# Two-layer routed kernel: the second layer's first expert takes its rows by one-hot products from SBUF, and TensorE gets more filler products

## The chip, the cores and the metric

The kernel runs on one core of a Trainium2 chip. The core has TensorE (products, into PSUM), VectorE, ScalarE and GpSimd, and SyncE, which only starts transfers. Each has its own instruction stream, and they meet at semaphores. The time is the device time of one execution in microseconds (us), and a kernel's time is the median of its runs.

## What is computed

1,024 tokens of 128 numbers pass two layers. The core of the reference is:

```python
# layer one: conditioned projection, then top 2 of 8 experts for each token, width 512
x = x + L0_ffn(L0_cond(x, cond_8, ...), ...)
# layer two, L1_cond: one gated block (width 256) for each batch row, then the routed part:
S = jax.nn.sigmoid(xt @ Wg).T
G, I = jax.lax.top_k(S, k)              # k = 256 tokens for each of 8 experts
ex = xt[I]
hid = gelu(einsum('ekh,ehf->ekf', ex, W1) + b1)
out = (einsum('ekf,efh->ekh', hid, W2) + b2) * G[..., None]
new_x = zeros_like(xt).at[I].add(out)
```

In layer two each expert chooses its 256 best tokens, so a token may be taken by none, one or several experts, and the results of all that took it are added.

## The kernel before

The eight token blocks of 128 are the unit of everything. All order is written by hand: each engine has one list of instructions, with semaphore waits in it.

*Layer one.* After routing, GpSimd gathers 16 blocks of sorted token copies from a DRAM table into a ring of four buffers (`gather`, L401), each once the transpose four blocks back is done. TensorE turns a block (`turn_x`, L528), and runs 23 pairs of a block and an expert through `up` (L540) and `down0` (L552); ScalarE does the activations, VectorE adds. SyncE issues the late weights of this layer behind the third transpose, and each transpose after that releases weights of layer two (L356 to L365). Ahead of the first gathered block stand 15 filler products `keep_warm(bank[3], 15)` (L526): products of ones whose result nobody reads.

*The block before the routed part of layer two* (L578 to L626) leaves the tokens in SBUF as `row[:, c]`, the 128 token numbers and then 8 scores, and copies them to the table `rows1` in DRAM.

*The threshold search.* For each expert the 256th largest score is found by six steps of a 16-way search. In a step VectorE counts how many scores reach a threshold (from the second narrow step on ScalarE counts a half of them), VectorE makes a 0/1 value of it, TensorE sums it by a product with `same` (L641), and VectorE makes the next threshold. TensorE has nothing else to do in it. Then the threshold is spread by a transpose (L644), and 23 small products (L647 to L655) count for every token its place among the 256 of each expert; VectorE makes `posi` of them.

*Slots.* For expert e, VectorE compares `loc1` with the columns (`place`, L1133), a 128x1024 one-hot in one of two buffers; TensorE sums it with `hlfv` (`find_slots`, L657, eight products), VectorE turns the sum into an index (`index`, L1139), and GpSimd gathers the 256 rows from `rows1` by it (`gather1`, L426, two DMAs of 128 rows). `hlfv` is made by ScalarE and GpSimd from `hlf1h`. Up to now TensorE does the slots of experts 0 to 3 ahead of the first `turn_xg(0)`, the others between the first experts' products.

*Experts.* For each one: `turn_xg` (transposes, L666), ScalarE's copy to `xgT`, `up1` twice (L674), ScalarE's gelu, `down_e` (L686); VectorE's `score` (L1152) adds the bias and multiplies by the gathered score. The results of experts 0 to 5 are scattered by GpSimd into planes in DRAM (`add`, L433), read back by SyncE and added by VectorE; those of experts 6 and 7 are put in place by one-hot products (`spread_out`, L696). GpSimd's order in this part is fixed: the gathers of five experts, then the scatters of expert e and the gathers of expert e+5 in turn (L444 to L450). TensorE's order stands from L707 on.

## Time and profile before

| | us |
|---|---|
| median of 3 runs | 167.22 |
| lowest and highest run | 165.81, 168.01 |
| the profiled execution, whole | 167.43 |
| its span, first to last instruction | 165.6 |
| busy: TensorE, VectorE, ScalarE, GpSimd | 139.7, 89.8, 77.8, 64.0 |

The profile is one execution. Its names for the engines are PE (TensorE), PEld (its weight loads), DVE (VectorE), ACT (ScalarE), POOL (GpSimd) and SPq (SyncE's transfers). A float32 product is shown as two matmul instructions.
### The profile page before, as it was taken

Reading aid. Unit: us, or ns where it says so; the run is one execution under the profiler, and the core shown is the slowest. Engines: PE = TensorE matmul, PEld = TensorE weight load, DVE = VectorE, ACT = ScalarE, POOL = GpSimd, SP = SyncE. Lnnn points to the kernel's source line nnn. Section 1 sums busy time; section 2 is a strip of 40 time slices with the busy share of each in tenths; the row PEclk is TensorE's granted clock in tenths of the full one; section 3 lists DMA queues with packets and bytes.
Section 4 is the critical chain, followed back from the end, with each engine's and each line's share of the span. In section 5 each row is a group of like instructions: output and inputs, shape, how many; then the busy total and the mean of one; then the engine's idle time right before and its main releaser. Section 6 shows DMA issues by size and latency. Waiting matters only on the chain.

```text
span 165.6 us, 3403 instructions
## 1 busy us (share of the span) xinstructions
PE 139.7 (84%) x1038; PEld 117.4 (71%) x1038; DVE 89.8 (54%) x301; ACT 77.8 (47%) x232; POOL 64.0 (39%) x67
## 2 busy tenths in 40 slices
PE   7999569999999999997999711499889996599991
PEld 3857259999899999843899600335689875498990
DVE  0388482466445455334798777564251394536182
ACT  1688316767676665501578654500417443324100
POOL 0000574555376454534000000017887778763000
PEclk9999965999999999999999975569999999999999
DMA  5995117999987941118019840001111354645604
GB/s 167 366 402 169 35 50 232 395 395 380 381 297 247 315 183 39 45 33 253 1 45 404 312 140 0 0 2 38 50 50 50 101 154 150 176 119 162 182 0 127
DMA packets 20595, 27.52 MB, mean 166 GB/s; under 512 B 2082, under 2 KB 14754, under 8 KB 20194
## 3 DMA queue, kind: packets, MB, share of 16 engines
q1 hardware_dynamic: 17570, 22.78, 40.2%
q0 software_dynamic: 1920, 4.00, 7.6%
q10 hardware_dynamic: 1088, 0.52, 1.1%
q8 instruction: 9, 0.15, 0.3%
q14 instruction: 8, 0.07, 0.1%
HBM read 20.71 MB, written 6.59 MB: 165 GB/s over the span
## 4 chain that ended last, share of the span: by engine, by line
PE 55%; DMA 16%; DVE 11%; POOL 6%; issue 5%; ACT 4%; ACTq 0%; DVEq 0%; POOLq 0%
PE bank L548 12%; PE bank L558 10%; DMA xs<-rows,gidx 6%; PE bank L692 5%; DMA xg<-rows,idx 5%; PE bank L702 4%; PE bank L682 3%; PE bank L592 3%; PE bank L460 3%; PE bank L662 3%; POOL xg L430 2%; POOL plane L437 2%; DMA got<-picked 2%; PE bank L601 2%; DMA rows<-c_tok 2%
## 5 line engine op out<-in xcount | busy, mean ns | idle before, releaser
L779 ACT ACTIVATE hT<-bank,w_now 128x128 f32<-128x128 f32 x92 | 26.3, 368 | 14.2 <-PE bank L548 14.2
L404 POOL DMA_INDIRECT xs<-rows,gidx x16 | 15.7, 982 | 27.8 <-DMA rows<-c_tok 17.6
L548 PE MATMUL bank<-xg,w_now 128*128 (+1 forms) x184 | 26.4, 290 | 0.0
L558 PE MATMUL bank<-w_sb,hT 128*128 (+1 forms) x184 | 25.3, 282 | 0.3 <-ACT hT L779 0.3
L548 PEld LDWEIGHTS bank<-xg,w_now 128*128 128x128 f32 x184 | 24.3, 206 | 0.3 <-issue 0.3
L558 PEld LDWEIGHTS bank<-w_sb,hT 128*128 128x128 f32 x184 | 23.2, 198 | 0.5 <-ACT hT L779 0.5
L866 ACT ACTIVATE h1T<-bank,c_sb 128x256 f32<-128x256 f32 x32 | 13.4, 471 | 19.0 <-PE bank L682 19.0
L460 PE MATMUL bank<-ones 128*128 128x512 bf16 x75 | 20.9, 422 | 1.1 <-DVE ones L901 1.1
L409 POOL DMA_INDIRECT picked<-y,sidx x16 | 15.4, 960 | 12.9 <-DVE y L1007 12.0
L430 POOL DMA_INDIRECT xg<-rows,idx x16 | 17.2, 1074 | 6.3 <-issue 3.7
L682 PE MATMUL bank<-xgT,v_sb 128*128 128x256 f32 x64 | 16.5, 383 | 0.5 <-ACT xgT L857 0.5
L1001 DVE TENSOR_TENSOR yt<-bank,b_sb 128x128 f32<-128x128 f32 x23 | 6.7, 291 | 17.5 <-PE bank L558 15.9
L692 PEld LDWEIGHTS bank<-v_sb,h1T 128*128 128x128 f32 x128 | 15.3, 192 | 1.0 <-ACT h1T L866 0.8
L692 PE MATMUL bank<-v_sb,h1T 128*128 128x128 f32 x128 | 15.9, 277 | 0.1
L437 POOL DMA_INDIRECT plane<-x_sb,idx x12 | 12.8, 1071 | 4.3 <-issue 2.7
L1156 DVE TENSOR_TENSOR yb<-bank,c2b_sb 128x128 f32<-128x128 f32 x16 | 4.7, 292 | 17.4 <-issue 11.1
L460 PEld LDWEIGHTS bank<-ones 128*128 128x128 bf16 x75 | 7.7, 110 | 8.5 <-issue 2.2
L441 POOL TENSOR_TENSOR hlfv<-hlf1h,cst 128x128 bf16<-128x128 bf16 x1 | 0.8, 777 | 31.6 <-DVE hlf1h L1132 31.6
L682 PEld LDWEIGHTS bank<-xgT,v_sb 128*128 128x128 f32 x64 | 11.0, 191 | 1.6 <-ACT xgT L857 0.7
L976 DVE COPY w_now<-w_sb 128x516 f32 (+1 forms) x23 | 11.0, 478 | 1.7 <-DVE exi L963 1.0
L1007 DVE SCALAR_TENSOR_TENSOR y<-yt,pairm,y 128x128 f32 (+1 forms) x23 | 8.1, 351 | 5.6 <-DVE yt L1001 5.3
L772 ACT ACTIVATE xg<-bank,first_sb 128x128 f32<-128x128 f32 x16 | 6.1, 380 | 5.9 <-PE bank L533 5.9
(192 smaller groups left out, 211.3 us busy)
## 6 DMA issues: line engine op xcount, KB each, us to landing
v_sb<-in_v SPq DMA_DIRECT2D x16, 256.0 KB
cw_sb<-in_cond_w SPq DMA_DIRECT2D x8, 386.5 KB
plane<-y SPq DMA_DIRECT2D x6, 512.0 KB, 5.3
w_sb<-plane SPq DMA_DIRECT2D x6, 512.0 KB, 4.1
w_sb<-in_w SPq DMA_DIRECT2D x2, 1024.0 KB, 8.2
w_sb<-in_w SPq DMA_DIRECT2D x1, 1290.0 KB, 7.2
w_sb<-in_w SPq DMA_DIRECT2D x1, 774.0 KB, 4.4
rows<-row SPq DMA_DIRECT2D x1, 544.0 KB, 3.4
```

The costliest lines, as they stand in the source:

```text
L404: pool.indirect_dma_start(out=xs[:, b % RING], out_offset=None, in_=rows0, in_offset=rows_at(gidx, b)).then_inc(gathered[b % RING], 16)
L409: pool.indirect_dma_start(out=picked, out_offset=rows_at(sidx, b), in_=y0[:, b], in_offset=None).then_inc(scattered, 16)
L430: pool.indirect_dma_start(out=xg[:, i], out_offset=None, in_=rows1, in_offset=rows_at(idx1, i)).then_inc(gathered1[e], 16)
L437: pool.indirect_dma_start(out=plane[e], out_offset=rows_at(idx1, i), in_=y1[:, e % Y1_RING, h], in_offset=None).then_inc(added[e], 16)
L460: pe.matmul(out_bank[:], ones[:], ones[:].unsqueeze(1).to_broadcast([P, 4, P]), start=True, stop=True)
L548: mm = pe.matmul(bank[2 + j % 2][:, P * f:P * f + P], w1_now[:, j % WB_RING, P * f:P * f + P], xsT[:, bass.ds((j - e) * P, P)], start=True ...
L558: mm = pe.matmul(bank[6 + j % 2][:, 0:C], hT[:, j % 2, P * f:P * f + P], w2_sb[:, bass.ds(e * (NF * C) + f * C, C)], start=(f == 0), stop= ...
L682: mm = pe.matmul(bank[2 + u % 3][:, CAP * f:CAP * f + CAP], v1_sb[:, e, P * fc:P * fc + P], xgT[:, e % 2], start=True, stop=True)
L692: mm = pe.matmul(bank[6 + h][:, 0:C], h1T[:, e % 2, f, P * h:P * h + P], v2_sb[:, e, f], start=(f == 0), stop=(f == NF - 1))
L779: ins = act.activation(hT[:, j % 2, P * f:P * f + P], bank[2 + j % 2][:, P * f:P * f + P], ACT.Relu, bias=w1_now[:, j % WB_RING, F + f:F + ...
L866: act.activation(h1T[:, e % 2, fc], bank[2 + (2 * e + h) % 3][:, CAP * f:CAP * f + CAP], ACT.Gelu, bias=c1_sb[:, e * NF + fc:e * NF + fc + ...
L976: v.tensor_copy(w1_now[:, j % WB_RING], w1_sb[:, bass.ds(e * FW, FW)]).then_inc(w1_now_ready, 1)
```

## The change

There are three parts.

*Fillers.* The 15 fillers ahead of the first gathered block become 23; five new ones stand behind the first transpose of layer one; five new ones stand in each of the five later search steps, ahead of the wait for VectorE's 0/1 value.

*The first expert's rows from SBUF.* VectorE makes `posf`, expert 0's places as float numbers, and eight one-hots `pick1h[c]` of 128x256 (token by slot) by comparing with a row of counting numbers. They lie in buffers that later hold one-hots of `spread_out`. TensorE multiplies `row[:, c]` by each and sums over c (`select_first`), which gives expert 0's rows turned already; `turn_xg(0)` falls away. Expert 0's rows are still gathered too, since `score` reads their scores; VectorE now waits for that gather ahead of the first `score`.

*Order.* `ORDER = [1, 0, 2, ...]`: slots are found, and rows gathered, first for expert 1, then for expert 0, then for the others. On TensorE only expert 1's slots stand ahead of the selection; the others are spread over the products of experts 0 to 2.

```diff
@@ -218,6 +218,7 @@
         iota_t = y0[:, NC:2 * NC].rearrange("p c d -> p (c d)")
         spread1h = [w2_sb[:, 2 * T:3 * T], w2_sb[:, 3 * T:4 * T],
                     y0[:, 2 * NC:3 * NC].rearrange("p c d -> p (c d)"), hT[:].rearrange("p r f -> p (r f)")]
+        pick1h = [spread1h[2 + c // 4][:, CAP * (c % 4):CAP * (c % 4) + CAP] for c in range(NC)]
         idx1f = sb("idx1f", [P, (E - PLANES) * NH])
         part = [(w1_sb, w2_sb)[e // 4][:, T * (e % 4):T * (e % 4) + T] for e in range(PLANES)]
         x1 = c_tok
@@ -254,6 +255,7 @@
         pg_ = sb("pg_", [P, NC, E])
         past = sb("past", [P, NC, E])
         posi = sb("posi", [P, NC * E], I16)
+        posf = sb("posf", [P, NC])
         half = sb("half", [P, NC * E], I16)
         loc1 = sb("loc1", [P, E, NC], I16)
 
@@ -307,6 +309,7 @@
         enough_ready, counted, tau_ready, tau_spread, gteq_ready, prefix1, onehot1, slots1, idx1_ready = (sem(n) for n in (
             "enough_ready", "counted", "tau_ready", "tau_spread", "gteq_ready", "prefix1", "onehot1", "slots1", "idx1_ready"))
 
+        posf_ready, pick_ready = sem("posf_ready"), sem("pick_ready")
         first_tau, rest_ready, below_ready, signs_counted = (sem(n) for n in (
             "first_tau", "rest_ready", "below_ready", "signs_counted"))
         gathered1 = [sem(f"gathered1_{e}") for e in range(E)]
@@ -319,8 +322,8 @@
         iota_ready, spread_ready, summed = sem("iota_ready"), sem("spread_ready"), sem("summed")
 
         W1_EARLY, W2_EARLY = 5, 4
-        AHEAD = 4
         GATHERS_AHEAD = 5
+        ORDER = [1, 0, *range(2, E)]
 
         block = ctx.enter_context(nc.Block())
 
@@ -424,7 +427,7 @@
                       allow_small_or_imprecise_dtypes=True).then_inc(iota_ready, 1)
 
             def gather1(e):
-                pool.wait_ge(idx1_ready, e + 1)
+                pool.wait_ge(idx1_ready, ORDER.index(e) + 1)
                 for h in range(NH):
                     i = e * NH + h
                     pool.indirect_dma_start(out=xg[:, i], out_offset=None, in_=rows1,
@@ -441,7 +444,7 @@
             pool.tensor_tensor(hlfv[:, :, :, 1], hlf1h[:].rearrange("p (c e) h -> p c e h", e=E),
                                const("cval").unsqueeze(2).unsqueeze(3).to_broadcast([P, NC, E, NH]), ALU.mult).then_inc(hlfv_ready[1], 1)
             pool.wait_ge(rows1_written, 16)
-            for e in range(GATHERS_AHEAD):
+            for e in ORDER[:GATHERS_AHEAD]:
                 gather1(e)
             pool.wait_ge(zeroed, 16 * PLANES)
             for e in range(PLANES):
@@ -523,7 +526,7 @@
                                start=(i == 0), stop=(i == K * NC - 1))
             mm.then_inc(slots, 1)
 
-            keep_warm(bank[3], 15)
+            keep_warm(bank[3], 23)
 
             def turn_x(b):
 
@@ -564,6 +567,8 @@
             for j in range(NPAIR + 2):
                 if j < NB:
                     turn_x(j)
+                if j == 0:
+                    keep_warm(bank[3], 5)
                 if 0 <= j - 1 < NPAIR:
                     up(j - 1)
                     if j < NPAIR:
@@ -637,6 +642,7 @@
                 mm = pe.matmul(bank[4][:, 0:1], same[:], coarse_enough[:, i:i + 1], start=(i == 0), stop=(i == 1))
             mm.then_inc(counted, 1)
             for s in range(1, STEPS):
+                keep_warm(bank[0], 5)
                 pe.wait_ge(enough_ready, s + 1)
                 pe.matmul(bank[4][:, 0:1], same[:], enough[:], start=True, stop=True).then_inc(counted, 1)
 
@@ -654,14 +660,22 @@
                 pe.matmul(bank[3][:, d * E:NC * E], ones[:], gteq[:, 1, 0:(NC - d) * E], start=False, stop=False)
             pe.matmul(bank[3][:, 0:NC * E], tri[:], gteq[:, 1], start=False, stop=True).then_inc(prefix1, 1)
 
-            def find_slots(e):
-                pe.wait_ge(onehot1, e + 1)
-                if e:
-                    pe.wait_ge(idx1_ready, e)
+            def find_slots(n):
+                e = ORDER[n]
+                pe.wait_ge(onehot1, n + 1)
+                if n:
+                    pe.wait_ge(idx1_ready, n)
                 for c in range(NC):
-                    mm = pe.matmul(bank[1][:, 0:2 * NH], one1[:, e % 2, :, c],
+                    mm = pe.matmul(bank[1][:, 0:2 * NH], one1[:, n % 2, :, c],
                                    hlfv[:, c, e].rearrange("p v h -> p (v h)"), start=(c == 0), stop=(c == NC - 1))
                 mm.then_inc(slots1, 1)
+
+            def select_first():
+                pe.wait_ge(row_ready, NC)
+                for c in range(NC):
+                    pe.wait_ge(pick_ready, c + 1)
+                    mm = pe.matmul(bank[0][:, 0:CAP], row[:, c, 0:C], pick1h[c], start=(c == 0), stop=(c == NC - 1))
+                mm.then_inc(xg_turned, 1)
 
             def turn_xg(e):
                 pe.wait_ge(gathered1[e], 16 * NH)
@@ -708,28 +722,29 @@
             keep_warm(bank[7], 6)
             for hlfv_part in hlfv_ready:
                 pe.wait_ge(hlfv_part, 1)
-            for e in range(AHEAD):
-                find_slots(e)
-                keep_warm(bank[7], 3)
-
-
-
-            turn_xg(0)
+            find_slots(0)
+            keep_warm(bank[7], 2)
+            select_first()
+            find_slots(1)
+            keep_warm(bank[7], 1)
             up1(0, 0)
-            find_slots(AHEAD)
+            find_slots(2)
             up1(0, 1)
-            find_slots(AHEAD + 1)
+            find_slots(3)
             turn_xg(1)
-            find_slots(AHEAD + 2)
+            find_slots(4)
             down_e(0)
             up1(1, 0)
+            find_slots(5)
             turn_xg(2)
             up1(1, 1)
-            find_slots(AHEAD + 3)
+            find_slots(6)
             for e in range(2, E):
                 if e + 1 < E:
                     turn_xg(e + 1)
                 up1(e, 0)
+                if e == 2:
+                    find_slots(E - 1)
                 down_e(e - 1)
                 up1(e, 1)
                 if e > PLANES:
@@ -1124,22 +1139,27 @@
             link(v.tensor_tensor(pg_[:], bank[2][:, 0:NC * E].rearrange("p (c e) -> p c e", e=E), gt, ALU.mult))
             v.tensor_tensor(pg_[:], pg_[:], past[:], ALU.add)
             link(v.tensor_tensor(pe_[:], bank[3][:, 0:NC * E].rearrange("p (c e) -> p c e", e=E), at, ALU.mult))
+            v.tensor_tensor(posf[:], pg_[:, :, 0], pe_[:, :, 0], ALU.add).then_inc(posf_ready, 1)
             link(v.tensor_tensor(posi[:].rearrange("p (c e) -> p c e", e=E), pg_[:], pe_[:], ALU.add))
             v.tensor_scalar(half[:], posi[:], 7, None, ALU.logical_shift_right)
             link(v.tensor_scalar(loc1[:].rearrange("p e c -> p c e"), posi[:].rearrange("p (c e) -> p c e", e=E), P - 1, None,
                                  ALU.bitwise_and))
 
             v.tensor_tensor(hlf1h[:], bc(iota[:, 0:NH], 1, NC * E), bc(half[:], 2, NH), ALU.is_equal).then_inc(hlf1h_ready, 1)
-            def place(e):
-                if e >= 2:
-                    v.wait_ge(slots1, e - 1)
-                v.tensor_tensor(one1[:, e % 2], cols1[:, :, 0:NC], bc(loc1[:, e], 1, P),
+            def place(n):
+                if n >= 2:
+                    v.wait_ge(slots1, n - 1)
+                v.tensor_tensor(one1[:, n % 2], cols1[:, :, 0:NC], bc(loc1[:, ORDER[n]], 1, P),
                                 ALU.is_equal).then_inc(onehot1, 1)
 
-            def index(e):
-                v.wait_ge(slots1, e + 1)
+            def index(n):
+                e = ORDER[n]
+                v.wait_ge(slots1, n + 1)
                 int_sum(idx1[:, NH * e:NH * e + NH],
                         bank[1][:, 0:2 * NH].rearrange("p (v h) -> p h v", v=2)).then_inc(idx1_ready, 1)
+
+            def pick(c):
+                v.tensor_scalar(pick1h[c], iota_t[:, 0:CAP], posf[:, c:c + 1], None, ALU.is_equal).then_inc(pick_ready, 1)
 
             def spread_rows():
                 v.wait_ge(idx1_ready, E)
@@ -1164,12 +1184,20 @@
                 v.wait_ge(part_in[e], 16)
                 link(v.tensor_tensor(acc, acc, part[e], ALU.add))
 
+            place(0)
+            v.wait_ge(posf_ready, 1)
+            v.wait_ge(iota_ready, 1)
+            for c in range(3):
+                pick(c)
+            index(0)
+            for c in range(3, NC):
+                pick(c)
+            place(1)
+            for n in range(1, E - 1):
+                place(n + 1)
+                index(n)
             v.wait_ge(in_c2b, 16)
-            for e in range(E - 1):
-                place(e)
-                index(e)
-
-            place(E - 1)
+            v.wait_ge(gathered1[0], 16 * NH)
             for e in range(E):
                 for h in range(NH):
                     score(e, h)
```

What stands on the engines at the places in question follows. TensorE, from the last of the running counts to the slots behind the first `up1`, before (L460 is a filler, L662 the slots, L671 the turning, L682 `up1`):

```order
L655 MATMUL bank3<-gteq,tri 128x64
L460 MATMUL bank7<-ones 128x512 x6
L662 MATMUL bank1<-hlfv,slot1h 128x4 x8
L460 MATMUL bank7<-ones 128x512 x3
...
L671 MATMUL bank0<-cst,xg 128x128 x2
L682 MATMUL bank2<-xgT,v1_sb 128x256 x2
L662 MATMUL bank1<-hlfv,slot1h 128x4 x8
```

The same place now (L463 is a filler, L669 the slots, L677 the selection, L696 `up1`):

```order
L661 MATMUL bank3<-gteq,tri 128x64
L463 MATMUL bank7<-ones 128x512 x6
L669 MATMUL bank1<-hlfv,slot1h 128x4 x8
L463 MATMUL bank7<-ones 128x512 x2
L677 MATMUL bank0<-y0,row 128x256 x4
L677 MATMUL bank0<-hT,row 128x256 x4
L669 MATMUL bank1<-hlfv,slot1h 128x4 x8
L463 MATMUL bank7<-ones 128x512
L696 MATMUL bank2<-xgT,v1_sb 128x256 x2
```

Three of four slot searches (in the rows left out above, each with three fillers) have moved behind the first expert's products, and eight products of 128x256 stand ahead of the second search.

VectorE, from the integer places to the second index, before (L1136 is `place`, L899 `index`):

```order
L1128 TENSOR_SCALAR half<-posi 128x64
L1129 TENSOR_SCALAR loc1<-posi 128x8x8
L1132 TENSOR_TENSOR hlf1h<-iota,half 128x128
L1136 TENSOR_TENSOR slot1h<-xT_sb,loc1 128x1024
L899 TENSOR_REDUCE idx1<-bank1 128x2
```

And now, from the float places on (L1152 is `place`, L1162 a pick, L914 `index`):

```order
L1142 TENSOR_TENSOR posf<-pg_,pe_ 128x8
L1143 TENSOR_TENSOR posi<-pg_,pe_ 128x64
L1144 TENSOR_SCALAR half<-posi 128x64
L1145 TENSOR_SCALAR loc1<-posi 128x8x8
L1148 TENSOR_TENSOR hlf1h<-iota,half 128x128
L1152 TENSOR_TENSOR slot1h<-xT_sb,loc1 128x1024
L1162 TENSOR_SCALAR y0<-y0,posf 128x256 x3
L914 TENSOR_REDUCE idx1<-bank1 128x2
L1162 TENSOR_SCALAR y0<-y0,posf 128x256
L1162 TENSOR_SCALAR hT<-y0,posf 128x256 x4
L1152 TENSOR_TENSOR slot1h<-xT_sb,loc1 128x1024 x2
L914 TENSOR_REDUCE idx1<-bank1 128x2
```

Three picks stand ahead of the first index, five and two one-hots ahead of the second. GpSimd's list of gathers and scatters has the same length and shape as before; only experts 0 and 1 have changed places in it.

## Rows read from the trace of the kernel before

**Rows 1.** The page, TensorE's granted clock in 40 slices of 4.14 us

```profile
PEclk9999965999999999999999975569999999999999
```

**Rows 2.** Stretches: ends, length, PE busy (instructions), granted clock, DMA share, GB/s

```profile
18.90:21.90 3.00, 0.33 (x1) 1.00 0.16 46
21.90:28.70 6.80, 6.04 (x29) 0.50 0.48 142
93.60:97.00 3.40, 1.77 (x14) 1.00 0.26 100
97.00:110.60 13.60, 5.51 (x43) 0.50 0.13 41
```

**Rows 3.** Timeline of TensorE, layer one: start, length, line, operands, idle before

```profile
15.48 3.40 PE L460 MATMUL bank<-ones 128*128 128x512 bf16 x15
20.84 0.33 PE L533 MATMUL bank<-cst,xs 128*128 128x128 f32 x1 [1.96 <-DMA xs<-rows,gidx]
22.66 0.47 PE L533 MATMUL bank<-cst,xs 128*128 128x128 f32 x1 [1.50 <-DMA xs<-rows,gidx]
```

**Rows 4.** The chain that ended last, in order of time: start, length, what

```profile
19.64 2.98 DMA xs<-rows,gidx
...
23.14 1.71 PE bank L548 x8
...
26.76 1.71 PE bank L558 x8
...
29.67 0.89 PE bank L558 x8
...
34.74 7.38 DMA xs<-rows,gidx
...
145.44 0.87 PE bank L682 x4
```

**Rows 5.** Timeline of TensorE: one search step, running counts, fillers behind them

```profile
101.68 0.18 PE L641 MATMUL bank<-enough,same 128*128 128x1 bf16 x1 [1.44 <-DVE enough L1102]
...
106.36 0.23 PE L499 MATMUL bank<-gteq,tri 128*128 128x64 bf16 x1 [0.45 <-DVE gteq L1116]
...
107.34 2.75 PE L460 MATMUL bank<-ones 128*128 128x512 bf16 x6
```

**Rows 6.** Timeline of all engines, from the first one-hot of slots to the scatters

```profile
109.18 0.68 DVE L1136 TENSOR_TENSOR slot1h<-xT_sb,loc 128x1024 bf16<-128x1024 bf16 x1
...
110.22 0.62 PE L662 MATMUL bank<-hlfv,slot1h 128*128 128x4 bf16 x8
...
110.88 0.16 DVE L899 TENSOR_REDUCE idx<-bank 128x2 int32<-128x4 f32 x1 [1.02 <-PE bank L662]
...
111.83 1.02 POOL L430 DMA_INDIRECT xg<-rows,idx  x1 [1.71 <-DVE idx L899]
...
113.16 0.95 POOL L430 DMA_INDIRECT xg<-rows,idx  x1 [0.31 <-issue]
...
114.42 1.06 POOL L430 DMA_INDIRECT xg<-rows,idx  x1 [0.30 <-DVE idx L899]
...
116.73 1.13 PE L682 MATMUL bank<-xgT,v_sb 128*128 128x256 f32 x4 [0.47 <-ACT xgT L857]
...
118.54 1.38 POOL L430 DMA_INDIRECT xg<-rows,idx  x1 [0.30 <-issue]
...
125.75 0.99 POOL L437 DMA_INDIRECT plane<-x_sb,idx  x1 [0.30 <-issue]
```

**Rows 7.** Timeline of TensorE, the turning of experts 6 and 7

```profile
139.02 0.44 PE L671 MATMUL bank<-cst,xg 128*128 128x128 f32 x2 [1.37 <-DMA xg<-rows,idx]
...
145.00 0.44 PE L671 MATMUL bank<-cst,xg 128*128 128x128 f32 x2 [2.03 <-DMA xg<-rows,idx]
```

**Rows 8.** Timeline of SyncE's queue, the late weights of layer one

```profile
25.09 0.80 SPq L331 DMA_DIRECT2D w_sb<-in_w  x2
```

**Rows 9.** Timeline, VectorE's wide comparisons and the gather over them

```profile
133.22 1.42 DVE L1149 TENSOR_SCALAR w_sb<-y,idx1f 128x1024 f32<-128x1024 f32 x2
133.44 1.39 POOL L430 DMA_INDIRECT xg<-rows,idx  x1 [0.30 <-issue]
```

## The prediction

> **What bounds the kernel now.** I read the page first, for the clock row; then the stretches by clock; then the chain that ended last, in order of time; then the timeline of each engine around the places that the diff touches; last the waits of the tail. The page's clock row [rows 1] is at full level except for two dips. The stretches say what came before each [rows 2]: TensorE was busy 0.33 of 3.0 us before the first, and then had 0.50 of its clock for 6.8 us in which it was busy 6.04 us; before the second it was busy 1.77 of 3.4 us (by the code mostly transposes), and then had 0.50 for 13.6 us. Full is 2.4 GHz, 0.50 is 1.2 GHz.
>
> The first dip lies in layer one. Fifteen fillers end at 18.9, the first gathered block comes at 20.84 after 1.96 us of idleness, the second at 22.66 [rows 3], and from there the chain runs over TensorE: groups of eight at 1.71 us, which later take 0.89 us [rows 4]. These groups, and nothing else, set the pace there. At 34.74 the chain goes over a gather that takes 7.38 us to land: the ring is four blocks deep, and four turns of two groups and a transpose are 4 x 1.9 = 7.6 us, so this gather is just on the edge.
>
> The second dip is the threshold search. Between two steps TensorE idles 1.44 us and works 0.18 [rows 5], a period of 1.62. The step is VectorE's and ScalarE's, but TensorE's small product, a transpose and the running counts (106.36 to the fillers at 107.34) are on the path, at half clock.
>
> The tail is GpSimd's. From 111.83 on it issues 16 gathers and 12 scatters in a fixed order, with 0.30 us between two of them [rows 6]; ten gathers are through when the first scatter starts at 125.75. TensorE waits 1.37 and 2.03 us for the landings of experts 6 and 7, at 139.02 and 145.00 [rows 7], and from 145.00 on it has a fixed piece of work to the end. So what moves GpSimd's queue moves the end, and what only gives TensorE its first expert sooner does not.
>
> **The change part by part.** The profiled execution took 167.43 us (span 165.6), the runs' median is 167.22; I sum against 167.43 and take 0.2 off at the end.
>
> *Front fillers.* Eight more of 0.227 us (3.40 for 15 [rows 3]) are 1.8 us: they end near 20.7, ahead of 20.84, and delay nothing; the cover is the first gather's flight, and 0.1 us is all that is left of it, so a filler more would cost its 0.23 in full. The five behind the first transpose are 1.1 us in a gap of 1.50. If they keep the clock up, three groups of 1.71 become 0.89 (2.46), the second transpose's 0.47 becomes the first one's 0.33 (0.14), and 0.3 goes from two more transposes and the group in which the clock rose: 2.9 us. Not all of it stays. The third gather, issued 1.35 behind the second, should land near 24.0 by the second's 2.98 [rows 4], where TensorE now arrives at 23.9: nothing. But the late weights are issued at 25.09 [rows 8] behind the third transpose, which comes only some 0.7 us sooner; so the loads run 0.7 sooner, TensorE 2.9 sooner, and the gather of 7.38 us shares the DMA engines with them. Bounds: 2.9 if its flight stays as it is, 0.7 if it lands only where the loads allow. Its place in the ring is paced by the transposes, not by the loads, so I go near the upper end: **2.3 us**. Behind it come pairs bound by TensorE, which keep it.
>
> *Search fillers.* Five at full clock are 1.1 us, in an idle time of 1.44: they delay nothing, with 0.3 us in hand. If the clock stays up, each of five products of 0.18 saves between 0 and 0.1 (0.05, so 0.25), the transpose 0.14 as above, the running counts about half of 0.98. VectorE and ScalarE are not touched. Bounds 0.6 and 1.1, I take **0.9 us**.
>
> *The float positions* are one small operation on VectorE, 128x8, ahead of the integer ones. The trace has none of this shape there; nothing is the lower bound, the index reduction's 0.16 [rows 6] the upper. I take **0.15 us**, on the path to the first one-hot.
>
> *Picks.* Three of 128x256 stand ahead of the first index. Two comparisons of 128x1024 took 1.42 us [rows 9], so one of 256 columns is between a quarter of 0.71, 0.18, and 0.33; I take 0.25. They start behind the one-hot that ends at 109.86 and are done at 110.6, before the index at 110.88 [rows 6]: nothing, with 0.25 in hand. That index is now expert 1's and starts the queue as before.
>
> *Selection.* TensorE does eight products of 128x256 before it looks for the next expert's slots. Two such products take 0.87 us in the chain [rows 4], so eight are 3.5 us. The first slots end at 110.84, two fillers near 111.3, the selection at 114.8, the slots of expert 0 at 115.4, its index at 115.5. GpSimd starts its third gather 0.3 us later, at 115.8, where before it started at 114.42 [rows 6]. It idles there, and everything is queued behind: eight gathers, then scatters and gathers in turn. **+1.4 us** on the landings of experts 5, 6 and 7, and on the end. By the pitch of the selection alone it is 1.2 to 1.6; it is 0.3 if the queue recovers (below).
>
> What TensorE wins is that expert 0's first layer starts at 115.5 and not at 116.73 [rows 6]. It gives this back: two more slot searches stand behind it, and at expert 5 it waits for GpSimd anyway.
>
> One gather of GpSimd that lies over the 128x1024 comparisons took 1.39 us, where 0.99 is common [rows 6, 9], so the two engines hinder each other. The Trainium skill, "SBUF — State Buffer", section "Who interferes with whom", says that VectorE in a two-port mode and GpSimd shut each other out for a whole instruction. By it the three picks would wait for GpSimd's product, which releases the slots at 110.22, and the first index would come 0.1 us later: 165.7 in place of 165.6. The trace agrees in direction; it has no pick to show the size.
>
> Sum: 167.43 - 2.3 - 0.9 + 0.15 + 1.4 = 165.8, and against the median 165.6.
>
> **The rivals.**
> *The queue recovers.* A gather took 1.38 us at 118.54 while VectorE writes one-hots, against 0.99 at 125.75 [rows 6]. If such stretches fall into GpSimd's new idle time, the shift shrinks from 1.4 to 0.3: 164.5. For it: two one-hots do move there. Against it: four stay.
> *The loads take the front back.* The gather of 7.38 us has no slack now. With 0.7 kept of 2.3: 167.2.
> *The front fillers don't hold the clock.* 2.3 lost: 167.9. Against it: behind them TensorE never idles half a us.
> *The other side: search fillers at half clock.* The clock fell at 97, and the first five fillers start only near 96.5. At half clock one takes 0.46 (2.75 for six [rows 5]); five are 2.3 us and no longer fit into 1.44: each of four steps becomes 0.85 us longer, 3.4 us, and the 0.9 is lost: 169.9, and 3.5 more if the selection runs at half clock too. It decides from the second step on. Against it: such fillers are themselves work, and from 22.66 on steady work had the clock back at 28.7; a fall that lasts one or two steps costs 0.9 to 1.7.
> The Trainium skill, "TensorE: Matmul & The Clock Gate", "Part 4: PE-mode transpose", says that a transpose does not count as busy for the clock as other products do. It speaks against the search fillers: by it the stretch before 97 is nearly idle, however full it looks, and they start too late. The trace agrees as far as the clock fell behind 1.77 us of such work in 3.4.
>
> **How the numbers follow.** My forecast 0.60, its own range 164.7 to 166.7; the queue recovers 0.15; the loads 0.12; half clock in the search 0.08; front fillers idle 0.05. The range goes from 163.9 (recovery with all of the 2.9) to 168.2, which leaves out the half-clock case and the far ends of the others. The measurement tells about 2%, 3.3 us, from no change: below 163.9 lies the low end of the recovery and a tail of the forecast, 0.12; above 170.6 more than half of the half-clock case, 0.05; the rest is 0.83.
>
> **What would show it.** In the changed profile: no dip at 22 to 28, the first groups behind the second block at 0.89; search steps still 1.6 us, at full clock; GpSimd with a gap of more than 1 us ahead of its third gather, that gather 1.4 later behind the first one than now; TensorE waiting over 0.4 us for expert 5. I am wrong in the layer-two step if that gap is there and the distance from the first gather to the end has not grown; in the front if a gather there flies over 8 us and TensorE waits for it.

## The result and the profile after

| | before | changed |
|---|---|---|
| median of 10 runs, us | 167.06 | 169.26 |
| lowest and highest | 165.81, 168.01 | 167.72, 170.74 |
| profiled execution, whole | 167.43 | 168.06 |
| its span | 165.6 | 166.3 |

The ratio is 1.0122, with a 95% interval from 1.0077 to 1.0167: the changed kernel is slower by 1.2%. I had forecast 165.6 us and a range from 163.9 to 168.2; the median lies above it. The ratios leave disturbed executions out, so they need not be the quotient of the medians.

The page's clock row, in answer to [rows 1]:

```profile
PEclk9969999999999999999999999999997899999999
```

Both dips of before are gone. There is a short one in the third slice, ahead of everything that the change touches, and one in the expert part. The stretches, in answer to [rows 2]; the last three columns are granted clock, DMA share and GB/s:

```profile
7.60:10.80 3.20, 3.20 (x5) 0.50 0.99 407
22.00:28.00 6.00, 5.23 (x36) 1.00 0.34 95
97.00:110.00 13.00, 8.60 (x63) 1.00 0.15 45
123.60:126.90 3.30, 2.17 (x24) 1.00 0.21 56
127.10:130.30 3.20, 3.20 (x17) 0.50 0.13 42
```

So the fillers did what they say: the clock is full from 22 to 28 and in the whole search. The dip at 7.6 puts off the first gathered block to 22.36 (20.84 before). The two kernels are alike there, and of the profiles shown below run 6's alone has it too.

TensorE's timeline in layer one, in answer to [rows 3]:

```profile
22.36 0.33 PE L536 MATMUL bank<-cst,xs 128*128 128x128 f32 x1 [0.32 <-DMA xs<-rows,gidx]
...
24.15 0.33 PE L536 MATMUL bank<-cst,xs 128*128 128x128 f32 x1 [0.39 <-DMA xs<-rows,gidx]
...
32.55 0.33 PE L536 MATMUL bank<-cst,xs 128*128 128x128 f32 x1 [0.93 <-DMA xs<-rows,gidx]
```

The idle 1.96 and 1.50 us became 0.32 and 0.39. But the sixth block, for which nobody waited before, now costs 0.93 us. The chain, in answer to [rows 4], goes over its gather, and no longer over the one at 34.74:

```profile
26.18 6.33 DMA xs<-rows,gidx
...
32.88 1.14 PE bank L551 x8
34.02 0.89 PE bank L561 x8
```

The search and what follows on TensorE, in answer to [rows 5]:

```profile
100.16 0.18 PE L647 MATMUL bank<-enough,same 128*128 128x1 bf16 x1 [0.33 <-DVE enough L1117]
100.20 1.24 PE L463 MATMUL bank<-ones 128*128 128x512 bf16 x5
101.77 0.18 PE L647 MATMUL bank<-enough,same 128*128 128x1 bf16 x1 [0.34 <-DVE enough L1117]
...
106.92 1.46 PE L463 MATMUL bank<-ones 128*128 128x512 bf16 x6
109.87 0.63 PE L669 MATMUL bank<-hlfv,slot1h 128*128 128x4 bf16 x8 [1.49 <-POOL hlfv L444]
```

A search step lasts 1.61 us (1.62 before), with 0.33 to 0.34 idle left. The six fillers of 2.75 us take 1.46 at full clock, and 1.49 us stand open behind them.

The routing, in answer to [rows 6], from the timeline of all engines:

```profile
108.99 0.78 POOL L444 TENSOR_TENSOR hlfv<-hlf1h,cst 128x128 bf16<-128x128 bf16 x1 [30.79 <-DVE hlf1h L1148]
109.42 1.02 DVE L1162 TENSOR_SCALAR y<-y,posf 128x256 f32<-128x256 f32 x3
...
110.54 0.16 DVE L914 TENSOR_REDUCE idx<-bank 128x2 int32<-128x4 f32 x1
...
110.79 1.89 PE L677 MATMUL bank<-y,row 128*128 128x256 f32 x8
...
111.49 1.15 POOL L433 DMA_INDIRECT xg<-rows,idx  x1 [1.72 <-DVE idx L914]
...
112.52 1.89 PE L677 MATMUL bank<-hT,row 128*128 128x256 f32 x8
...
115.32 1.15 POOL L433 DMA_INDIRECT xg<-rows,idx  x1 [1.28 <-DVE idx L914]
...
126.44 0.98 POOL L440 DMA_INDIRECT plane<-x_sb,idx  x1 [0.30 <-issue]
```

The third gather comes 3.83 us behind the first, where it was 2.59. And the waits of the tail, in answer to [rows 7]:

```profile
139.42 0.44 PE L685 MATMUL bank<-cst,xg 128*128 128x128 f32 x2 [0.31 <-DMA xg<-rows,idx]
...
145.63 0.44 PE L685 MATMUL bank<-cst,xg 128*128 128x128 f32 x2 [2.26 <-DMA xg<-rows,idx]
```

Expert 7 is turned 34.14 us behind GpSimd's first gather, where it was 33.17. TensorE does not wait for expert 5 in this profile, though the prediction has a wait of over 0.4 us for it as a sign; at full clock such waits are there, 0.77 us in run 13, but run 12, without the selection, has 1.06, so this sign tells nothing of the selection.

### The profile page after: what moved, and what is told of

Read it like the earlier page. It is cut to its first block, busy times and chain, and to the rows that moved or that the text cites. A ratio compares the mean times of both kernels' runs of the same rounds, so it can differ in the third digit from the quotient of the medians.

```text
span 166.3 us, 3501 instructions
## 1 busy us (share of the span) xinstructions
PE 147.7 (89%) x1081; PEld 121.2 (73%) x1081; DVE 91.4 (55%) x310; ACT 77.9 (47%) x232; POOL 63.8 (38%) x67
## 4 chain that ended last, share of the span: by engine, by line
PE 53%; POOL 12%; DMA 12%; DVE 8%; issue 7%; ACT 5%; DVEq 0%; ACTq 0%; POOLq 0%
PE bank L551 11%; PE bank L561 10%; POOL xg L433 5%; PE bank L716 4%; DMA xg<-rows,idx 4%; DMA xs<-rows,gidx 4%; POOL plane L440 4%; PE bank L706 3%; PE bank L696 3%; POOL xs L407 3%; PE bank L463 3%; PE bank L597 3%; PE bank L486 2%; PE bank L677 2%; PE bank L606 2%
## 5 line engine op out<-in xcount | busy, mean ns | idle before, releaser
L463 PE MATMUL bank<-ones 128*128 128x512 bf16 x104 | 26.4, 394 | 1.1 <-DVE ones L916 1.1
L561 PE MATMUL bank<-w_sb,hT 128*128 (+1 forms) x184 | 24.5, 276 | 0.4 <-ACT hT L794 0.3
L551 PE MATMUL bank<-xg,w_now 128*128 (+1 forms) x184 | 24.7, 277 | 0.0
L561 PEld LDWEIGHTS bank<-w_sb,hT 128*128 128x128 f32 x184 | 22.4, 192 | 0.8 <-ACT hT L794 0.5
L551 PEld LDWEIGHTS bank<-xg,w_now 128*128 128x128 f32 x184 | 22.3, 192 | 0.7 <-issue 0.7
L463 PEld LDWEIGHTS bank<-ones 128*128 128x128 bf16 x104 | 10.1, 104 | 10.5 <-issue 1.1
L706 PE MATMUL bank<-v_sb,h1T 128*128 128x128 f32 x128 | 17.6, 296 | 0.1
L706 PEld LDWEIGHTS bank<-v_sb,h1T 128*128 128x128 f32 x128 | 16.6, 207 | 1.2 <-ACT h1T L881 1.1
L696 PE MATMUL bank<-xgT,v_sb 128*128 128x256 f32 x64 | 16.6, 384 | 0.0
L696 PEld LDWEIGHTS bank<-xgT,v_sb 128*128 128x128 f32 x64 | 11.3, 195 | 1.0
```

The source lines that it names most:

```text
L463: pe.matmul(out_bank[:], ones[:], ones[:].unsqueeze(1).to_broadcast([P, 4, P]), start=True, stop=True)
L551: mm = pe.matmul(bank[2 + j % 2][:, P * f:P * f + P], w1_now[:, j % WB_RING, P * f:P * f + P], xsT[:, bass.ds((j - e) * P, P)], start=True ...
L561: mm = pe.matmul(bank[6 + j % 2][:, 0:C], hT[:, j % 2, P * f:P * f + P], w2_sb[:, bass.ds(e * (NF * C) + f * C, C)], start=(f == 0), stop= ...
L696: mm = pe.matmul(bank[2 + u % 3][:, CAP * f:CAP * f + CAP], v1_sb[:, e, P * fc:P * fc + P], xgT[:, e % 2], start=True, stop=True)
L706: mm = pe.matmul(bank[6 + h][:, 0:C], h1T[:, e % 2, f, P * h:P * h + P], v2_sb[:, e, f], start=(f == 0), stop=(f == NF - 1))
```

## The experiments

Fifteen runs follow, each beside the kernel before, whose median was 166.81 us beside runs 1 to 4, 167.00 beside 5 to 8, 166.57 beside 9 to 12 and 167.26 beside 13 to 15. Ratios are to before; the changed kernel's is 1.0122. "Layer one" is the time from the start of the first block's transpose to the start of the last product of `down0`: 49.1 us in before's profile and 48.1 in the changed kernel's. (Some expectations count to the end of that product, 0.3 us more.)

### The parts alone

Run 1, the front fillers alone:

```diff
-            keep_warm(bank[3], 15)
+            keep_warm(bank[3], 23)
...
                     turn_x(j)
+                if j == 0:
+                    keep_warm(bank[3], 5)
```

> The kernel before with the front fillers alone (8 more, and 5 behind the first transpose). Theory A (the loads take part of the gain back, the cost of the change is in layer two): 0.7 to 1.5 us faster than before, because in the changed profile 46.9 us lie between the first block and the end of layer one, against 47.9. Theory B (the front fillers themselves are the loss: the clock stays up, transposes and so the gathers and late loads meet, and in executions where the old dip was short anything earlier only collides): no gain or 0.5 to 2 us slower. My prediction had said 2.3 us faster.

167.17 us, ratio 1.0053 (1.0007 to 1.0099). Layer one was 48.6 us, with a wait of 0.81 us at the sixth block. So the profile has a small gain and the times have none: the interval lies wholly above 1. Theory A's gain of 0.7 us is excluded, and Theory B stands as far as no gain goes; how large the loss is can't be said.

Run 2, the search fillers alone, and run 11, the same kernel at another time:

```diff
             for s in range(1, STEPS):
+                keep_warm(bank[0], 5)
                 pe.wait_ge(enough_ready, s + 1)
```

> The kernel before with the five fillers in each of the five later search steps alone. Theory A: 0.5 us faster (the changed profile has 14.5 us from the last coarse count to the first slots, float positions included, against 15.0). Theory B (in some executions the clock falls all the same and the fillers run at half of it, or the clock that is held here falls later, in the tail): no gain, up to 1.5 us slower, and a spread between executions that is wider than before.

> The search fillers alone, the same kernel as in the second run, beside its neighbours on this chip. There it was 1.7 % slower than before, while front and search fillers together were not slower, and with 12 covering fillers it was level. If Theory K holds this comes out 0.5 to 1.7 % slower again. If it comes out level, the second run was one side of a wide spread and the search fillers are worth nothing either way.

169.05 us, ratio 1.0173 (1.0093 to 1.0253), and then 167.22 us, 1.0003 (0.9950 to 1.0055). The first number alone would have been strong evidence of a loss, and the second takes it back. The search fillers bring no gain that can be measured; whether they cost anything alone stays open.

Run 3, the selection, picks and new order without added fillers:

```diff
-            keep_warm(bank[3], 23)
+            keep_warm(bank[3], 15)
...
-                if j == 0:
-                    keep_warm(bank[3], 5)
...
-                keep_warm(bank[0], 5)
```

> The selection, the float positions, the picks and the new order, without any of the added fillers. Theory A (GpSimd's queue idles ahead of its third gather and half of it is not made up): 1.0 to 1.5 us slower than before. Theory C (the selection runs at half clock without the search fillers, as the clock came back at 110.7 only, when it has just started): 2.5 us or more slower, with eight products of 0.85 us in the profile of a late rise. If fillers carry the loss (B): within 0.5 us of before.

169.22 us, ratio 1.0100 (1.0034 to 1.0165). In its profile the clock came back only at 114.7. TensorE's and GpSimd's rows:

```profile
111.05 3.62 PE L674 MATMUL bank<-y,row 128*128 128x256 f32 x8
```

```profile
111.37 1.15 POOL L433 DMA_INDIRECT xg<-rows,idx  x1 [1.73 <-DVE idx L911]
...
117.38 1.15 POOL L433 DMA_INDIRECT xg<-rows,idx  x1 [3.46 <-DVE idx L911]
```

The first four products take 3.62 us and not 1.89, and the third gather comes 6.01 us behind the first. So without the search fillers the selection can meet the low clock, as Theory C has it; the profiled execution took 171.62 us, though, and the ratio, 1.0% or 1.7 us, is under the 2.5 us or more of that theory. The selection with its new order costs without any added filler.

Run 4, front and search fillers without the selection:

> Front and search fillers together, without the selection and the new order. If the parts add up, the sum of the first two runs; Theory A: 1.2 to 2.0 us faster. Theory B: no gain or slower, and then most of the 2.2 us of the changed kernel stands here.

167.31 us, ratio 0.9991 (0.9936 to 1.0045): level. All fillers together neither gain nor lose that can be measured, so the changed kernel's loss is not theirs: its interval, from 1.0077, lies wholly above this one. Its profile shows where the clock goes once the search is filled (length, TensorE busy, granted clock):

```profile
107.00:110.50 3.50, 1.93 (x14) 1.00 0.01 2
110.70:120.80 10.10, 9.63 (x51) 0.50 0.17 45
```

The dip has moved from the search, where TensorE had nothing to do, to the first experts.

### Layer one: which loads

Runs 5 and 6 issue the v loads (the weights `v1` and `v2` of layer two) behind the last transpose of layer one, and the load of `x` ahead of them, without and with the front fillers:

```diff
-                sp.wait_ge(x_turned, 2 * e + 2)
-                load(v1_sb[:, e], v1[:, e * F:(e + 1) * F], in_v)
-                load(v2_sb[:, e].rearrange("p f c -> p (f c)"), ...)
+            sp.wait_ge(x_turned, 2 * E)
             load(x_sb[:], x.rearrange("(c p) d -> p c d", p=P), in_x)
+            for e in range(E):
+                load(v1_sb[:, e], v1[:, e * F:(e + 1) * F], in_v)
+                load(v2_sb[:, e].rearrange("p f c -> p (f c)"), ...)
```

> The kernel before, but the 16 loads of layer two's v weights (4 MB) are issued behind the last transpose of layer one, and no longer in turn with its gathers. Theory L (the gathers of layer one are late because these loads fill the DMA engines): layer one, from the first block's transpose to its last product, 0 to 0.5 us shorter than the 49.4 of before, where only 0.22 us of such a wait stood in the profile; whole time within 0.5 us of before. Theory N (the gathers' flight has another cause): no change at all in the flights of 5 to 7 us.

> The front fillers with the same late v loads. In the first run the front fillers made layer one only 0.5 us shorter (48.9 for 49.4), with a wait of 0.81 us at the sixth block and 0.25 at a later one. Theory L: these waits shrink where the v loads cause them, and layer one takes 47.0 to 48.0 us, 1.5 to 2.4 less than before, near the 2.3 that I predicted. Theory L2 (it is the late weights of layer one itself, 1.8 MB ahead of the sixth block's gather, not the v loads): the wait at the sixth block stays, only the later ones go, 48.3 to 48.8 us. Theory N: 48.9 us again.

Without front fillers: 165.82 us, ratio 0.9903 (0.9851 to 0.9955), layer one 48.2. With them: 166.06 us, 1.0005 (0.9966 to 1.0044), layer one 47.4. The v loads do cost layer one, more than I had expected in before (1% of the whole is 1.6 us, and the profile's layer one is 0.9 us shorter). In run 6 the length is Theory L's, but the wait at the sixth block is still there, and that is Theory L2, the late weights of layer one itself:

```profile
32.77 0.33 PE L534 MATMUL bank<-cst,xs 128*128 128x128 f32 x1 [0.96 <-DMA xs<-rows,gidx]
```

Run 6 has the same late loads as run 5 and the shortest layer one so far, and yet it is level, with an interval wholly above run 5's. So these two can't both be taken at their word; what late loads and front fillers are worth has to be read from all pairs of runs (below).

### Covering the wait behind the search

Runs 7 and 10 put 12 fillers in place of 6 behind the running counts, in run 2's kernel and in the changed one:

```diff
-            keep_warm(bank[7], 6)
+            keep_warm(bank[7], 12)
             for hlfv_part in hlfv_ready:
```

> The search fillers, and 12 in place of 6 fillers ahead of the first slots. Theory K (fillers that hold the clock up are half as long, so the six behind the running counts, 2.75 us at half clock and 1.46 at full, leave TensorE idle for 1.4 us, and the clock falls just behind the search, where it costs): no dip between 100 and 125 us in the profile, 0.5 to 1.5 us faster than before, and so 1.5 to 3 us faster than the search fillers alone. Theory M (the loss of the search fillers has another source): as slow as they were, 169 us.

> The changed kernel with 12 in place of 6 fillers ahead of the first slots, so that the wait for GpSimd's product is covered at full clock too. Theory K (uncovered at full clock, this wait drops the clock behind it in some executions, in the selection or among the first experts): 0.5 to 1.5 us faster than the changed kernel and a narrower spread, 168 to 168.8. Theory M (the search fillers' loss is not there): 169.3 as before.

166.69 us, ratio 1.0008 (0.9965 to 1.0051), and 170.20 us, 1.0148 (1.0049 to 1.0247). Run 7 is below run 2, as Theory K wants, but no more than level with run 11, and so with before; a gain of 0.5 us is not there. Nor did the cover keep the clock in its profile (an execution of 170.76 us): the dip fell on the running counts and the covering fillers themselves, and the first slots came 6.05 us behind the last product of the search, 5.29 before.

```profile
109.50:112.70 3.20, 3.20 (x30) 0.50 0.01 3
```

The changed kernel's profile in run 10 has no dip in the whole stretch from 100 to 125 us:

```profile
100.00:125.00 25.00, 21.58 (x167) 1.00 0.09 23
```

and it is no faster than without the cover. So the clock's dips behind the search are real, but the changed kernel is slow without them too.

### The selection

Run 8 looks for expert 0's slots ahead of the selection:

```diff
             keep_warm(bank[7], 2)
-            select_first()
             find_slots(1)
+            select_first()
...
             index(0)
-            for c in range(3, NC):
-                pick(c)
             place(1)
-            for n in range(1, E - 1):
+            pick(3)
+            index(1)
+            for c in range(4, NC):
+                pick(c)
+            place(2)
+            for n in range(2, E - 1):
```

> The changed kernel, with expert 0's slot search ahead of the selection (picks 4 to 8 behind its index). Theory A (the selection delays the second index, GpSimd idles 1.3 us): the third gather starts 2.6 to 2.9 us behind the first, not 3.8; expert 7 lands 0.6 to 1.2 us sooner behind the first gather; 0.6 to 1.2 us faster than the changed kernel, about 168.0 to 168.6. Rival (what costs is the work of the selection on TensorE and the dips of its clock, not GpSimd's gap): the gap closes and the time stays within 0.4 us of the changed kernel's 169.3.

168.65 us, ratio 1.0143 (1.0091 to 1.0194): no better by the ratio, and the median lies between what the two theories gave. GpSimd's timeline shows why:

```profile
110.96 1.02 POOL L433 DMA_INDIRECT xg<-rows,idx  x1 [1.73 <-DVE idx L914]
112.29 0.95 POOL L433 DMA_INDIRECT xg<-rows,idx  x1 [0.30 <-issue]
113.55 1.35 POOL L433 DMA_INDIRECT xg<-rows,idx  x1 [0.30 <-issue]
115.20 0.95 POOL L433 DMA_INDIRECT xg<-rows,idx  x1 [0.30 <-issue]
119.23 1.15 POOL L433 DMA_INDIRECT xg<-rows,idx  x1 [3.09 <-DVE idx L914]
```

The gap ahead of the third gather is gone, 2.59 us as before. It stands ahead of the fifth instead, and is longer, as a dip of the clock from 112.0 to 115.5 fell on the products. At both places the queue wants its next index sooner than the selection lets it be found. So this run does not part Theory A from its rival, and runs 9 and 14 have to.

Run 9 leaves out seven of the selection's eight products, so expert 0 works on wrong rows:

```diff
-                for c in range(NC):
-                    pe.wait_ge(pick_ready, c + 1)
-                    mm = pe.matmul(bank[0][:, 0:CAP], row[:, c, 0:C], pick1h[c], start=(c == 0), stop=(c == NC - 1))
+                pe.wait_ge(pick_ready, 1)
+                mm = pe.matmul(bank[0][:, 0:CAP], row[:, 0, 0:C], pick1h[0], start=True, stop=True)
```

> The changed kernel with one of the selection's eight products (the other seven blocks are left out of the sum, so expert 0 works on wrong rows; picks, gathers and all the rest stay). Theory A (the products' 3.5 us hold up the second slot search and so GpSimd's queue): the third gather starts 2.6 us behind the first, the first scatter 13.8 to 14.2 instead of 14.95, and the whole is 1.0 to 1.6 us faster than the changed kernel, 167.7 to 168.3. Rival (the picks and the new order cost, not the products): the gap closes but the time stays at 169.3 or falls by less than 0.5.

168.28 us, ratio 1.0052 (1.0001 to 1.0103), about 1 us under the changed kernel's 169.26. Its third gather comes 2.86 us behind the first. The direction is Theory A's, but the intervals overlap, and the clock was low from 111.3 to 121.5 in its profile.

### A version without the selection, and the selection put back into it

Run 12 keeps the old order and has all fillers, the 12 covering ones and the late v loads:

> No selection and the old order; front and search fillers, 12 covering fillers, and the v loads behind layer one. If the parts add: layer one 47.7 us in place of 49.4 (front fillers with late v loads), 0.5 from the search, no cost in the tail: 1.5 to 2.5 us faster than before, ratio 0.985 to 0.991. If late v loads alone were all of it (they gave 0.990 alone): 0.988 to 0.992. If the fillers' dips come back: 0.995 or more.

165.28 us, ratio 0.9914 (0.9867 to 0.9961). Its profile has full clock throughout, so it is the place to price the rest. Run 13 puts the selection and the new order back, run 14 the same with one of the eight products (wrong rows for expert 0, as in run 9), and run 15 is run 12 without the front fillers.

> The best version so far (front, search and covering fillers, late v loads; 0.991 of before) with the selection and the new order put back. There the clock had no dip in the profile, so this prices the selection alone. Theory A (GpSimd's queue): third gather 3.8 us behind the first and not 2.6, from the first gather to the end 0.9 to 1.5 us more than the best version's, the whole 0.9 to 1.5 us slower than it, ratio to before 0.997 to 1.001. If most of the changed kernel's loss was dips: within 0.5 us of the best version.

> The same with one of the eight selection products (seven blocks left out of the sum; picks and order stay). Theory A: the gap ahead of the third gather closes, to 2.6 to 2.9 us, and 0.8 to 1.4 us of the selection's cost go. If the order (two more slot searches behind the first products) costs: the gap closes, but less than 0.5 us comes back.

> The best version without the front fillers. If they are worth what the profiles of layer one show (47.4 and 47.7 us with them and late v loads, 48.5 without): 0.7 to 1.1 us slower than the best version. If they are worth nothing in time, as the first run has it (front fillers alone: no gain): within 0.4 us of it.

| run | median us | ratio (95%) | third gather behind the first | expert 7 turned behind the first gather |
|---|---|---|---|---|
| 12, no selection | 165.28 | 0.9914 (0.9867 to 0.9961) | 2.59 | 32.62 |
| 13, with selection | 167.40 | 0.9990 (0.9930 to 1.0050) | 3.83 | 34.18 |
| 14, one product | 165.37 | 0.9892 (0.9811 to 0.9973) | 2.85 | 35.19, with a dip from 111.0 to 121.2 |
| 15, no front fillers | 164.88 | 0.9890 (0.9812 to 0.9968) | 2.59 | 32.50 |

The rows of run 12 and run 13, GpSimd's first and third gather and TensorE's turning of expert 7:

```profile
109.14 1.03 POOL L431 DMA_INDIRECT xg<-rows,idx  x1 [1.72 <-DVE idx L903]
...
111.73 1.06 POOL L431 DMA_INDIRECT xg<-rows,idx  x1 [0.30 <-DVE idx L903]
```

```profile
141.76 0.44 PE L675 MATMUL bank<-cst,xg 128*128 128x128 f32 x2 [1.28 <-DMA xg<-rows,idx]
```

```profile
110.24 1.16 POOL L434 DMA_INDIRECT xg<-rows,idx  x1 [1.72 <-DVE idx L915]
...
114.07 1.15 POOL L434 DMA_INDIRECT xg<-rows,idx  x1 [1.28 <-DVE idx L915]
```

```profile
144.42 0.44 PE L686 MATMUL bank<-cst,xg 128*128 128x128 f32 x2 [2.30 <-DMA xg<-rows,idx]
```

With the clock up in both, the selection moves expert 7 by 34.18 - 32.62 = 1.56 us, and TensorE waits for it 2.30 us in place of 1.28. The other profiles agree: without the selection expert 7 is turned 32.3 to 33.5 us behind the first gather (before and runs 1, 2, 4 to 7, 11, 12, 15), with all eight products at full clock 34.0 to 34.2 (the changed kernel, runs 10 and 13). The medians differ by 2.1 us, of which 0.7 lie in before's own medians beside them; the ratios differ by 0.8%, which is 1.3 us. The two intervals overlap a little, but three pairs of runs have the selection dearer: 0.8% here, 1.3% for the changed kernel over run 4, 1.0% for run 3 over before.

With one product the time is run 12's again. So the cost is the eight products', and not the picks' or the order's. The intervals of runs 13 and 14 overlap, as those of the changed kernel and run 9 do; what carries the reading is that both pairs fall alike, by 1.0% and 0.7%, and that the gap ahead of the third gather closes in both. The profile of run 14 can't show this by its tail, as a dip lies in it.

Run 15 is as fast as run 12: the front fillers are worth nothing that can be measured. Its stretches (length, busy, clock):

```profile
19.00:22.40 3.40, 0.50 (x2) 1.00 0.15 41
22.60:25.80 3.20, 2.65 (x13) 0.50 0.20 61
26.00:30.00 4.00, 4.00 (x36) 1.00 0.85 296
```

The dip that they remove was over at 25.9 here, where before's profile had it until 28.7, and layer one took 47.3 us, against 47.1 with them.

### Layer one over all profiles

Each run, before and the changed kernel left one profile. A single one says little of the kernel; all seventeen together say more. "Late v" are runs 5, 6 and 12 to 15.

| | without front fillers | with them |
|---|---|---|
| v loads as in before: profiles, layer one in us, mean | 5, 48.2 to 50.3, 49.0 | 6, 48.0 to 49.3, 48.5 |
| late v: profiles, layer one in us, mean | 2, 47.3 and 48.2, 47.7 | 4, 47.1 to 47.8, 47.4 |

The front fillers shorten layer one by 0.3 to 0.5 us on the mean, less than the 2.1 by which it differs between two profiles of one kernel (run 2, 50.3, and run 11, 48.2). In time the four pairs with and without them are +0.5% (run 1 to before), +1.0% (run 6 to 5), -0.1% (run 4 to 11) and +0.2% (run 12 to 15): no gain.

## Why the prediction was wrong

*Front fillers, 2.3 us: this step failed,* and of my rivals the one that came nearest is that the loads take the front back, which I gave 0.12, with 0.7 us kept. The mechanism is there, the dip goes and the groups take 0.89, but in time it gave nothing (run 1: 1.0053; run 15 against run 12: 164.88 to 165.28). Two things were mis-sized. First, I gave the loads 0.6 of the 2.9 us. In the changed profile layer one is 1.0 us shorter, and the sixth block alone takes 0.93 back. I looked for the edge at the eleventh block, whose gather was issued at 34.74, and held that a gather's place is paced by the transposes and not by the loads. But the sixth gather stands in GpSimd's queue at its own pace, 1.25 us a gather, and the late weights are issued behind the third transpose. Before, this gather went 0.35 us ahead of the weights:

```profile
24.74 0.95 POOL L404 DMA_INDIRECT xs<-rows,gidx  x1 [0.30 <-issue]
```

In the changed kernel they went 0.66 us ahead of it (26.18 in the chain above), as TensorE came to the third transpose 2.86 us behind the first one, and no longer 3.80:

```profile
25.52 0.81 SPq L334 DMA_DIRECT2D w_sb<-in_w  x2
```

A gather that was ahead of 1.8 MB is now behind them. All ten profiles with front fillers show it: the weights were 0.5 to 0.9 us ahead, and TensorE waited 0.1 to 1.3 us for the sixth block. Of the seven without them, the four with the gather ahead have no such wait; run 5's, whose weights happened to be 0.50 ahead, has one of 1.26 us; runs 7 and 11, with the weights ahead or level, have none. My sign for this failure, a gather that flies over 8 us, did not come: the one waited for took 6.33.

Second, the 2.9 us are one execution's. Its dip lasted 6.8 us. Of the seven profiles without front fillers three have it so long (before, runs 2 and 11), and four have 3.4 to 3.5 (runs 3, 5, 7 and 15). I read a cost of every execution off one. Why not even the 0.3 to 0.5 us by which layer one is shorter on the mean show in the times stays open; they are within the noise of the ratios.

*Search fillers, 0.9 us: mis-sized.* The clock stayed up, as forecast. From the coarse product to the last of the search there are 8.56 us in place of 8.59, so my 0.25 was 0.03. From the last one to the first slots there are 4.87 in place of 5.29, 0.42 us with the float positions in it. Together 0.45, where 0.9 less 0.15 is 0.75; in time none of it is seen (runs 4 and 11). The float positions cost 0.08 of my 0.15: with the search fillers and without them runs 4 and 11 have 4.79 us there. What I had weighed against the clock staying up, that only transposes stand ahead of the search, did no harm: the clock stayed up through the search in all twelve profiles with search fillers.

*Picks: right that they cost nothing,* but with 0.1 us in hand and not 0.25. They follow one another every 0.26 us, as priced, but each of them starts before the one ahead has ended: the first took 0.49 us and the others 0.34, and the three were done at 110.44. The rule of the Trainium skill that I weighed ("SBUF — State Buffer", "Who interferes with whom") would have let them start behind GpSimd's product. They started at 109.42, while that product lay from 108.99 to 109.77, and it is the pick that lay over it that took longer:

```profile
109.42 0.49 DVE L1162 TENSOR_SCALAR y<-y,posf 128x256 f32<-128x256 f32 x1
```

It was so in all seven profiles with picks, so the traces agree with the rule in direction; in size they show 0.15 us, less than a wait to the product's end.

*Selection, 1.4 us: right in mechanism, and somewhat small.* The gap came where it was forecast: 3.83 us in place of 2.59, 1.24 more, where I had 1.38. On expert 7 it is 1.56 us at full clock (runs 12 and 13), and in time 1.3 us (runs 12 and 13) to 2.2 (run 4 and the changed kernel). Little of the gap was made up: the first scatter came 14.95 us behind the first gather, 13.92 before, 1.03 later. The rival "the queue recovers", which needs 0.3, falls. I set the gather of 1.38 us in [rows 6] against 0.99 at 125.75, which is a scatter; the gathers there take 0.95 to 1.06, so the reading stands. The list ahead of the prediction says that three slot searches moved behind the first expert's products; two did, and the third stands between the selection and `up1`.

*The rival on the other side, search fillers at half clock,* did not happen in any profile. The number it gave, 169.9, is near the measured one and has nothing to do with it. Half clock did fall on the selection itself, in run 3, where the fillers were not there, and in run 8.

With front 0, search 0 and selection 1.3 to 2.2, the sum from 167.06 is 168.4 to 169.3, and 169.26 was measured. What is not settled is the spread. The changed kernel's two slowest executions, 170.51 and 170.74, had a mean granted clock of 0.996 and 0.995, its fastest, 167.72, one of 0.979. So low clock is not what makes an execution of it slow, and no trace shows one of its slow ones. The medians of runs 2 and 11, the same kernel, differ by 1.8 us. Two places where other profiles differ lie ahead of what layer two can reach: the first gather, at 18.1 to 20.0 us in sixteen profiles and at 22.08 in run 7's (170.76 us), and layer one itself, 50.3 and 48.2 us in runs 2 and 11.

## What to carry to other kernels

Before new work goes ahead of an index or a flag, ask which queue lives from it. Here GpSimd wanted an index each 2.6 us, and 3.5 us of products went in between, to save a wait of an engine that waits for GpSimd in the end anyway.

A dip of the clock seen in one profile is to be priced from several executions, and what runs earlier without it must be followed into the transfers: those whose issue waits for the faster engine can overtake those that stand in another queue.

## What the runs showed that I had not expected

The v loads of layer two cost layer one more than all that the change touches there. Issued behind its last transpose they gave 0.9903 alone, and 0.9890 with search and covering fillers (run 15, 164.88 us, the fastest version). That is 4 MB that nobody needs before the experts, moved out of the stretch in which gathers on the critical path fly. Four pairs of runs differ by these loads alone: -1.0% (run 5 to before), -0.5% (6 to 1), -1.2% (15 to 7) and -1.6% (13 to 10). The profiles show where. All eleven with the early loads have a wait of TensorE for a gather behind 42 us, 0.22 to 1.33 us for the longest (before's is the 0.22, for the gather issued at 34.74 in [rows 4]); none of the six with late loads has one over 0.03. The one in run 2:

```profile
53.45 0.33 PE L533 MATMUL bank<-cst,xs 128*128 128x128 f32 x1 [1.18 <-DMA xs<-rows,gidx]
```

Fillers are worth half as much time at full clock as at low clock. Six of them covered 2.75 us of a wait in before, and 1.46 in the changed kernel; a wait sized for them was left half open by making the clock better.
